# First FFN in chunk order 3, 2, 0, 1, with output projection, residual and norm placed inside the attention

### What does this kernel compute?

```python
def _L0_ffn_ref(x, ...):                     # x is norm(tokens) * (1 + cb) + sb
    x_mixed = _mix(x, mix_kernel)            # each token with its two neighbours
    h = einsum('bsd,pdm->bspm', x_mixed, W1) + b1            # 9 paths of 32
    stacked_paths = einsum('bspm,pmd->bspd', h, W2) + b2
    scores = tanh(x_mixed @ Wo1 + bo1) @ Wo2 + bo2
    weights = one_hot(argmax(scores), 9)
    collapsed = einsum('bspd,bsp->bsd', stacked_paths, weights)
    return _layernorm(x + collapsed, gamma, beta)

x = x + ga * attn0(h)                        # causal, 16 heads of 8
h = _layernorm(x) * (1 + cb) + sb
x = x + gb * ffn0(h)
h = _layernorm(x) * (1 + ca1) + sa1
x = x + ga1 * attn1(h)                       # linear attention in blocks of 32
x = x + gb1 * moe(...)                       # 8 experts
```

### What does the change do?

The FFN runs over `ffn_order` = 3, 2, 0, 1. The turn, projection, residual and statistics of chunks 3 and 2, and the turn of chunk 1, stand in the units of items 13 to 15 and use the ring's banks; those of chunks 1 and 0 stand around the first steps of the FFN. `attnT` is one buffer of 512 columns in place of four. In the sum's norm, three passes (subtract and scale; gamma; beta) and the addition to `X` become two `scalar_tensor_tensor` passes per tile, and beta is added to `X` by GpSimd. The cast of the hot rows goes to ScalarE. The turn and values of layer 1's chunk 0 stand behind the FFN's loop.

```diff
+        leaving = [c for g, c in items if g == GROUPS - 1]
+        ffn_order = [3, 2, 0, 1]
+        for s_, (at, steps) in enumerate(((first_unit[13], (4, 5, 9)), (first_unit[14], (3, 4, 7)),
+                                          (first_unit[15], (3,)))):
+            for what, k in zip(('attn', 'y', 'norm'), steps):
+                own.setdefault(at + k, []).append((what, s_))
+        norm_after = {first_unit[13] + 8: 0, first_unit[14] + 6: 1}
+        mix_after = first_unit[15] + 1
-                      + [('output', ITEMS - 1)])
+                      + [('y', 2), ('output', ITEMS - 1), ('attn', 3), ('y', 3), ('norm', 2), ('norm', 3)])
# GpSimd
+            def add_beta(s):
+                pool.wait_ge(nrm_ready, CH + s + 1)
+                xc = X[:, CT * leaving[s]:CT * leaving[s] + CT, :]
+                pool.tensor_tensor(xc, xc, gbg[:, 1:2, :].to_broadcast([P, CT, D]), ALU.add).then_inc(beta_added, 1)
...
+            rstd_of(CH + 2)
+            add_beta(0)
+            add_beta(1)
+            rstd_of(CH + 3)
+            add_beta(2)
+            add_beta(3)
# ScalarE, behind the attention
+            path_tanh(0)
+            copy_attn(3)
+            hidden(0)
+            modulate1(2)
+            mix_first(1)
+            cast_hot(0)
+            modulate1(3)
...
-                else:
-                    modulate2(0, 0, 0)
-                    copy_values(0)
+            modulate2(0, 0, 0)
+            copy_values(0)
# VectorE
+            def add_y(s):
+                dve.wait_ge(y_mm, s + 1)
...
+                stats_of(CH + s, x_row(t))
+            def norm_sum(f):
...
+                for i in range(CT):
+                    tmp = fsum[:, f % 2, i, :]
+                    ins = dve.scalar_tensor_tensor(tmp, tmp, mv[:, k % 2, i, 0:1], gbg[:, 0, :],
+                                                   ALU.subtract, ALU.mult)
...
+            def add_sum(f):
...
+                    ins = dve.scalar_tensor_tensor(row, fsum[:, f % 2, i, :], rstd[:, k % 2, i:i + 1], row,
+                                                   ALU.mult, ALU.add)
             best_path(0)
+            add_y(3)
+            mix_rest(1)
             copy_hot(0)
-            mix_rest(1)
+            norm1(3)
             for t in range(CH):
                 select(t)
+                if t >= 1:
+                    sum_stats(t - 1)
                 if t >= 2:
                     norm2(t - 2)
-                if t >= 1:
-                    sum_stats(t - 1)
...
+            norm2(CH - 2)
# TensorE
+            values(UNITS - 2)
+            project_out(2)
+            values(UNITS - 1)
+            pe.wait_ge(conv_ready, 1)
+            hidden_rows(0, 0)
+            turn_output(ITEMS - 1)
+            path_input(0)
+            turn_attn(3)
+            hidden_rows(0, 1)
+            hidden_rows(0, 2).then_inc(hid_mm, 1)
             path_scores(0)
+            project_out(3)
+            turn_norm(2)
             turn_hot(0)
...
+                if f + 1 < CH:
+                    paths(f + 1)
+                if f == 0:
+                    pe.wait_ge(hT_ready, 2 * CH)
...
+            turn2(0, 0)
+            project_values(0)
```

More of the change, by code:

```diff
@@ L244, in adaln_two_layers @@
         y_read = sem("y_read")
+        beta_added = sem("beta_added")
+        hot_cast = sem("hot_cast")
         conv_first = sem("conv_first")
@@ L421, in adaln_two_layers @@
                  for u in range(UNITS)}
+        leaving = [c for g, c in items if g == GROUPS - 1]
+        ffn_order = [3, 2, 0, 1]
+        assert leaving == [3, 2, 1, 0]
+        own = {}
+        for s_, (at, steps) in enumerate(((first_unit[13], (4, 5, 9)), (first_unit[14], (3, 4, 7)),
[4 more added lines that the diff above has]
+        mix_after = first_unit[15] + 1
         turns = {u: [('output', it) for it in range(ITEMS - 1) if first_unit[it + 1] + 2 == u]
-                 + [('maxima', it) for it in (found[u - 1] if u else [])] for u in range(UNITS)}
+                 + [('maxima', it) for it in (found[u - 1] if u else [])]
+                 + own.get(u, []) for u in range(UNITS)}
         assert all(len(f) < 2 for f in found.values())
@@ L437, in ring_bank, with last_in @@
             return HG + ring[e] % RING
+        def last_in(bank):
+            return [e for e in ring_order if ring_bank(e) == bank][-1]
         def head_rows(h, k):
@@ L684, in _ @@
                     later_constants()
-            for k in range(CH, 4 * CH):
-                if k == CH + 1:
+            def add_beta(s):
+                pool.wait_ge(nrm_ready, CH + s + 1)
+                xc = X[:, CT * leaving[s]:CT * leaving[s] + CT, :]
+                pool.tensor_tensor(xc, xc, gbg[:, 1:2, :].to_broadcast([P, CT, D]), ALU.add).then_inc(beta_added, 1)
+                pool.wait_ge(beta_added, s + 1)
+            rstd_of(CH + 2)
[4 more added lines that the diff above has]
+            add_beta(3)
+            for k in range(2 * CH, 4 * CH):
+                if k == 2 * CH:
                     pool.memset(vone[:, :, :, :, HD:HD + 1].rearrange("p b t h c -> p (b t h c)"), 1.0)\
@@ L791, in copy_item, with copy_attn, modulate1, mix_first @@
                 act.activation(oT[:, it % 2, :], ps[:, 7, :], ACT.Copy).then_inc(o_copied, 1)
+            def copy_attn(s):
+                act.wait_ge(at_turned, s + 1)
+                if s:
+                    act.wait_ge(y_mm, s)
+                act.activation(attnT, ps[:, ring_bank(('attn', s)), :], ACT.Copy).then_inc(at_ready, 1)
+            def modulate1(s):
+                act.wait_ge(tposed, CH + s + 1)
+                act.activation(hT[:, 1, 1 + CW * leaving[s]:1 + CW * leaving[s] + CW],
+                               ps[:, ring_bank(('norm', s)), :], ACT.Identity,
+                               bias=modc[:, 0, 2:3], scale=modc[:, 0, 3:4]).then_inc(hT_ready, 1)
+            def mix_first(f):
+                t = ffn_order[f]
+                act.wait_ge(hT_ready, CH + leaving.index(t) + 1)
+                if f >= 2:
+                    act.wait_ge(hid_mm, f - 1)
+                act.activation(cT[:, f % 2, :], hT[:, 1, 1 + CW * t:1 + CW * t + CW], ACT.Copy,
+                               scale=mixc[:, 1:2]).then_inc(conv_first, 1)
             maxima_rows(0)
@@ L798, in _ @@
                         maxima_rows(n)
+                    elif what == 'norm':
+                        modulate1(n)
                 if kb == 2 and it > 0:
                     copy_item(it - 1)
+                if u == first_unit[13]:
+                    act.wait_ge(w2_loaded, 16 * 12)
+                if u == mix_after:
+                    mix_first(0)
                 if u >= 3:
@@ L807, in _, with path_tanh, hidden @@
                        .then_inc(b_exped, 1)
+            copy_attn(2)
             copy_item(ITEMS - 1)
[L811 to L823, removed]
+            def path_tanh(f):
+                act.wait_ge(u_mm, f + 1)
                 act.activation(taug[0:DM, :], ps[0:DM, 7, :], ACT.Tanh, bias=bo1c[:, 0:1])\
                    .then_inc(t_ready, 1)
-                act.wait_ge(hid_mm, t + 1)
-                if t >= 1:
-                    act.wait_ge(hsel_ready, t)
+            def hidden(f):
+                act.wait_ge(hid_mm, f + 1)
+                if f >= 1:
+                    act.wait_ge(hsel_ready, f)
                 for g in range(NG):
@@ L831, in hidden, with cast_hot @@
                        .then_inc(hid_ready, 1)
+            def cast_hot(f):
+                act.wait_ge(hot_copied, f + 1)
+                act.activation(hsel[GR:GR + NP, 0, :], hotT[:, f % 2, :], ACT.Copy).then_inc(hot_cast, 1)
             def modulate2(which, t, bank):
@@ L846, in copy_values @@
                                ACT.Copy).then_inc(v2_ready, 1)
[L848 to L852, removed]
+            path_tanh(0)
+            copy_attn(3)
             hidden(0)
-            modulate(1, 2, 0, 1, 4)
+            modulate1(2)
             mix_first(1)
[L856 to L861, removed]
-                else:
-                    modulate2(0, 0, 0)
-                    copy_values(0)
[L865 to L868, removed]
+            cast_hot(0)
+            modulate1(3)
+            for f in range(CH):
+                if f + 2 < CH:
+                    mix_first(f + 2)
+                if f + 1 < CH:
+                    path_tanh(f + 1)
+                    hidden(f + 1)
+                act.wait_ge(ffn_mm, f + 1)
+                if f >= 2:
+                    act.wait_ge(ffn_read, f - 1)
+                act.activation(fsum[:, f % 2, :, :], ps[:, 6, :].rearrange("p (t d) -> p t d", t=CT), ACT.Copy)\
                    .then_inc(ffn_copied, 1)
+                if f + 1 < CH:
+                    cast_hot(f + 1)
+            modulate2(0, 0, 0)
+            copy_values(0)
             def copy_queries(t):
@@ L1081, in finish_item, with copy_attn, norm1, mix_rest @@
                    .then_inc(o_normed, 1)
+            def copy_attn(s):
```

(155 more changed lines are left out.)

18 lines of the change are left out of this document (9 added, 9 removed).

### What does the profiler show before the change?

One profiled execution on the slowest core, in us unless ns is written; L12 is line 12 of the kernel. 1 busy time (PEld: TensorE's weight loads), 2 busy tenths in 40 slices (PEclk: granted clock), 3 DMA queues, 4 the chain that ended last, 5 costly groups with the idle time before them and its releaser, 6 DMA issues.

```text
span 775.3 us, 17172 instructions
## 1 busy us (share of the span) xinstructions
PE 641.5 (83%) x6872; PEld 300.9 (39%) x6872; DVE 561.4 (72%) x1346; ACT 453.4 (58%) x875; POOL 154.7 (20%) x204
## 2 busy tenths in 40 slices
PE   4578988999998999899999999679768998624990
PEld 2443322333333333333332332426624555513880
DVE  6889899898888888888978652557877688630333
ACT  2512565777777776677778888333267878203430
POOL 7711010101011120010110111300112004452451
PEclk9957999999999999999999999969888999555996
DMA  4556800000600003200000000500000001003006
GB/s 130 148 146 122 203 1 1 3 1 1 121 4 1 2 1 78 47 2 1 1 2 1 2 2 1 232 14 1 0 2 3 3 3 32 19 17 74 25 28 176
DMA packets 32532, 31.99 MB, mean 41 GB/s; under 512 B 5124, under 2 KB 28812, under 8 KB 32196
## 3 DMA queue, kind: packets, MB, share of 16 engines
q1 hardware_dynamic: 29836, 27.77, 14.2%
q0 software_dynamic: 1792, 2.54, 1.1%
q10 hardware_dynamic: 824, 0.59, 0.3%
HBM read 20.64 MB, written 11.12 MB: 41 GB/s over the span
## 4 chain that ended last, share of the span: by engine, by line
PE 55%; DVE 26%; ACT 8%; issue 4%; DMA 2%; SPq 2%; POOL 2%; POOLq 0%; DVEq 0%; ACTq 0%
PE ps L1361 52%; DVE tmax L1051 11%; DVE KS L1187 3%; ACT pT L806 3%; SPq L469 2%; ACT QS L783 2%; DVE stats L946 2%; DVE nrm L960 1%; POOL slot_in_dram L702 1%; PE ps L1457 1%; ACT KS L885 1%; ACT KS L884 1%; DVE mv L951 1%; DMA KS<-picked_dram 1%; PE ps L1450 1%
## 5 line engine op out<-in xcount | busy, mean ns | idle before, releaser
L1051 DVE TENSOR_REDUCE tmax<-ps 128x1 f32<-128x512 f32 (+3 forms) x640 | 348.3, 602 | 56.2 <-PE ps L1361 52.4
L806 ACT ACTIVATE pT<-ps 128x512 f32<-128x512 f32 (+3 forms) x640 | 289.3, 546 | 120.4 <-PE ps L1361 119.2
L1361 PE MATMUL ps<-KS,QS 64*128 64x512 bf16 (+3 forms) x640 | 158.9, 366 | 31.9 <-DVE tmax L1051 18.0
L1361 PE MATMUL ps<-QS,KS 64*128 64x512 bf16 (+3 forms) x1280 | 164.9, 349 | 1.2 <-ACT pT L806 0.5
L1361 PE MATMUL ps<-pT,Vg 128*32 128x512 f32 (+3 forms) x1280 | 150.5, 543 | 2.2 <-ACT shared L791 1.8
L680 POOL TENSOR_SCALAR_AFFINE_SELECT pT<-pT 128x512 f32<-128x512 f32 x64 | 40.6, 634 | 385.1 <-ACT pT L806 384.9
L1361 PEld LDWEIGHTS ps<-KS,QS 64*128 64x128 bf16 x640 | 48.1, 94 | 171.6 <-DVE tmax L1051 132.1
L1361 PEld LDWEIGHTS ps<-QS,KS 64*128 64x128 bf16 x1280 | 63.6, 95 | 49.2 <-ACT pT L806 19.1
L1361 PE MATMUL ps<-causal,ident 64*128 64x64 bf16 (+1 forms) x512 | 49.7, 213 | 0.0
L610 POOL TENSOR_TENSOR rstd<-ve,neghalf 128x4 f32<-128x4 f32 x20 | 20.4, 1022 | 134.3 <-DVE ve L955 134.3
L1187 DVE SCALAR_TENSOR_TENSOR KS<-ps,KS 128x1024 f32<-128x1024 f32 x32 | 38.9, 1216 | 8.2 <-ACT KS L885 8.2
(11 more groups left out here) (205 smaller groups left out, 668.3 us busy)
## 6 DMA issues: line engine op xcount, KB each, us to landing
QS<-in_L_ffn_w_dram SPq DMA_DIRECT2D x2, 2048.0 KB, 10.4
qk_parts_dram<-shared SPq DMA_DIRECT2D x24, 128.0 KB, 2.6
KS<-qk_parts_dram SPq DMA_DIRECT2D x12, 192.0 KB
picked_dram<-zeros SPq DMA_DIRECT2D x1, 2048.0 KB, 17.9
KS<-picked_dram SPq DMA_DIRECT2D x8, 256.0 KB, 4.3
slot_in_dram<-zeros SPq DMA_DIRECT2D x1, 1320.0 KB, 12.5
QS<-qk_parts_dram SPq DMA_DIRECT2D x20, 64.0 KB
QS<-qk_parts_dram SPq DMA_DIRECT2D x6, 192.0 KB
```

Source lines behind the costliest of these rows:

```text
L806: act.activation(pT[:, u % 3, j, off:CW], ps[:, n % HG, off:CW], ACT.Exp, scale=SCALE)\
L1051: dve.tensor_reduce(tmax[:, it % 2, HG * qi + 2 * pr + o, kc:kc + 1], ps[:, ring_bank(('piece', 2 * a + o)), 0:piece_width(a)], AX.X, ALU. ...
L1361: return pe.matmul(o, lhsT, rhs, start=start, stop=stop, skip_group_check=True)
```

### How long did it take before?

| | |
|---|---|
| median of the timed runs | 779.61 us |
| the profiled execution: time / span | 777.0 / 775.3 us |
| busy: PE / DVE / ACT / POOL | 641.5 / 561.4 / 453.4 / 154.7 us |
| chain that ended last, by engine | PE 55%, DVE 26%, ACT 8%, issue 4% |
| last attention output written | 492.33 us |
| hot rows copied, chunks 0 to 3 (L1128) | 516.39, 527.47, 537.24, 548.63 us |
| one multiply or add of the sum's norm, 128x512 (L1148, L1149) | 0.69 us |
| four norm writes (L960), usual | 1.11 us |
| one `rstd` on POOL (L610) | 1.01 us |

### Faster or slower?

The edit cost 0.96% of the run time.

| | before | after |
|---|---|---|
| median of 16 runs each | 779.56 us | 787.49 us |
| ratio of the runs, 95% interval | | 1.0096 [1.0077, 1.0115] |
| profiled execution: time / span | 777.0 / 775.3 us | 788.8 / 787.1 us |
| busy: PE / DVE / ACT / POOL | 641.5 / 561.4 / 453.4 / 154.7 us | 651.9 / 559.1 / 455.2 / 160.7 us |

The kernel became 1.0% slower, where 9 us less was forecast. The mean granted clock of the new kernel's runs goes with their times: 0.915 at 780.8 us, 0.896 to 0.900 at 788 us.

A forecast was written before the change was run, and what follows sets the result against it. TensorE, mostly waiting on a serial chain after attention, and then VectorE were taken as limits in the rewritten stretch. 13.5 + 1.5 − 4.5 − 1.5 = 9 us off 779.6 gave 770.5 us, between 764 and 777.

The forecast's parts named there:

- The wait behind the attention goes: Between last attention output and first hidden matmul: chunks 3 and 2 move beside the last items; first masks from 516.8 to near 503 us.
- VectorE's delay by the new beta additions on GpSimd: Norm writes before the first masks: beside GpSimd's additions four take 4.28 us where 1.11 is usual; 2.5 us already subtracted.
- About 2 us for the work put into the attention: Last attention items: matmuls, copies and norms put into units TensorE fills (19.51 of 20 us) cost about 2 us, already subtracted.
- the gain of 13.5 us: Attention's end to first masks: about 13.5 us gained by the early chunks, after subtracting about 2 and 2.5 us of losses.
- 1 to 2 us gained in the FFN's steps by the fused norm and the cast on ScalarE: FFN chunks: VectorE sheds 1.3 and 0.4 us per chunk, so TensorE leads; 1 to 2 us more gained.
- 4 to 5 us for the tail behind the last select: Last select to query copy: chunk 0, third in the FFN, starts layer two; some 13 us replace 7.6, costing 4 to 5.
- 1.5 us for chunk 1, the last to be ready, when the second layer turns it: Layer two's third head: chunk 1, now last in the FFN, is turned behind its norm, costing 1.5 us.
- The strongest way to the other side: VectorE bursts among score maxima stall the bank ring, and chunk 0's tail idles TensorE into low clock: 783 us; slower 0.06.

### Why was the prediction wrong?

It forecast 770.5 us (764 to 777) and faster; measured were 787.49 us against 779.56 us. The main cause of the slowdown is the order 3, 2, 0, 1 against a second layer that starts with chunk 0 and goes on with chunk 1. When the last chunk of the FFN had been selected, VectorE and GpSimd still had to write statistics, two norms, the sum and two powers before chunk 0's rows could be turned for the second layer. With the second layer taking the rows in the order in which the FFN leaves them, the kernel took 771.5 us, 16.0 us less than the changed kernel and 1.0% less than the old one. That run computes the second layer on permuted rows; it is a price, not a version to ship. The second cause is the clock: with useless matmuls in two waits of TensorE the changed kernel took 779.2 us, 8.3 us less. Both edits together gave 763.4 us, so the two add up.

Step by step, with the stretches of the two profiled executions. Their marks are the last division of the attention, the "hot copies" (VectorE's copy of each chunk's chosen paths in the FFN, followed by the "masks", matmuls that spread it over the paths), and the "query copy" (ScalarE's first copy of layer 1's queries and keys). Between the 9 us less that were forecast and the 11.8 us more of this pair lie 20.8 us: 7.5 in the FFN's steps, 6.7 in the placement beside the attention, 2.3 in the tail, 2.6 behind it, and 1.7 before anything that was changed.

- **The wait behind the attention goes: right.** From the last attention division to the first hot copy 24.6 us became 9.0 us, 15.6 us less. The prediction had the first masks at 503 us from an attention that ends 2 us later; this stretch it had right within a microsecond. It had 2.5 us in it for VectorE's delay by the new beta additions on GpSimd; four norm writes took 3.25 us beside them and 1.1 us alone, 2.1 us more.
- **About 2 us for the work put into the attention: mis-sized, it measured 8.8 us.** With that work taken out again, the last stretch of the attention fell from 57.4 us to the 48.6 us of the old kernel. The prediction saw TensorE busy 19.51 of 20 us, and should have counted the work at its full duration: three turns of attention rows of 0.6 us, three projections of 1.2 us, two turns of norms of 0.6 us and one matmul of hidden rows of about 0.8 us are 7.4 us, and TensorE waited 1.24 us more for chunk 2's norm. An engine that is full pays for moved work in full. The first masks therefore ran at 512 us and not at 503 us, and the gain of 13.5 us was 6.8 us. (Three other kernels with this same attention took 58.7 us for the stretch, so the price is 8.8 to 10.2 us.)
- **1 to 2 us gained in the FFN's steps by the fused norm and the cast on ScalarE: failed, it measured 6.0 us lost.** The fused norm did save 1.0 us of VectorE in each chunk (1.3 were forecast), and the step that VectorE had limited shrank from 11.4 to 9.9 us. But the first two steps grew from 11.1 and 9.8 us to 14.3 and 14.1 us, as waits of TensorE of 3.6 and 2.2 us were each followed by a granted clock of 0.50, the lower of the two levels, under the densest matmuls of the stage. With matmuls in both waits the clock was 1.00 and the three steps took 30.9 us in place of 38.25 us, 1.3 us less than the old 32.2 us (at a clock of 0.95), which is in line with the forecast gain. The prediction had read the low clock of the old kernel as part of the wait that goes, and not asked what waits stay and what would run right behind them. The Trainium skill says in "TensorE: Matmul & The Clock Gate", section "HAM oscillation — how this bites in real kernels", that waits between bursts of matmuls let the engine be throttled, so that each burst starts cold; this case's trace agrees behind the first wait, with the 0.50 of 512 to 514 us, while behind the second the burst ran at 1.00 from 522 to 524 us before its clock fell.
- **4 to 5 us for the tail behind the last select: right in its mechanism, too small.** From the fourth hot copy to the query copy 15.0 us became 21.8 us, 6.8 us more. The chain from the last select to the query copy was put at 13 us and took 15.8 us. VectorE's and GpSimd's part was right (8.6 us forecast, 8.7 us measured). The rest took 7.0 us in place of 4.4 us, as the values and the projection took 5.5 us at the lower clock, where they took 3.0 us at the full one in the kernel with the second layer in the FFN's order. That the stretch is mainly the wait and not the clock was shown by filling these waits with matmuls as well: 777.4 us, with the tail still 20.6 us long.
- **1.5 us for chunk 1, the last to be ready, when the second layer turns it: right in its mechanism, too small in the profile.** Behind the query copy 4.1 us were lost; TensorE waited 3.8 us for that chunk's norm, and the clock was 0.50 behind. With only the first chunk taken early the kernel took 774.0 us: by the medians the later chunks account for 2.5 of the 16.0 us, by the stretch behind the query copy for 4.4 us. Which is right stays open.
- **The strongest way to the other side** named a stall of the PSUM banks that the score pieces share, and a tail that idles TensorE into its low clock. The tail was part of it; the main stretch of low clock was the FFN's first two steps, which it did not name, and the attention lost its time mainly to TensorE's own added matmuls.

The placement beside the attention, taken for itself, was a gain: undone, the kernel took 796.6 us, 9.1 us more (part of that is the serial form in which it was undone). With either of the two losses mended the rest of the change would at least have paid for itself.

The sum of the profiled pair is 1.7 + 8.8 − 15.6 + 6.0 + 6.8 + 4.1 = 11.8 us, and the medians differ by 7.9 us. How the difference is spread over these stretches in the other runs stays open, as only one execution of each kernel has a trace. It is not the same in each: in the kernel with only the first chunk taken early, the FFN's steps have the changed kernel's code and took 34.1 us in place of 38.25 us, as the low clock behind the 2.2 us wait lasted about 3 us there and 10 us here.

### What carries over to other kernels?

When a producer's order is turned round to start it earlier, look at what the next stage wants first: the chunk that gates the consumer should not be the last one produced, or the gain at one end is paid at the other. Work moved beside an engine that the windows show as full cost its whole duration here, so only the part beyond it was gained. And after shortening a wait of TensorE, ask what stands right behind the waits that are left: here two waits of 3.6 and 2.2 us made the following matmuls run at half clock, and cost 8.3 us together, more than their own length.

### What did the runs show of the hardware?

Six matmuls of 128x512 that compute nothing made the kernel 8.3 us faster, by keeping the granted clock at 1.00 over 32 us. Behind the wait of 2.2 us that ended at 521.6 us TensorE ran its matmuls at 1.00 until 524 us, and only then at the lower level, 0.50 until 534 us: here the fall came after the idle time, under a busy engine. In another execution with the same code in these steps the clock was at 1.00 again from 526 us on, and the steps took 34.1 us in place of 38.25 us.

Four norm writes on VectorE that usually take 1.1 us took 3.25 us while GpSimd added beta to X for 2.61 us. The Trainium skill, "SBUF — State Buffer", section "Who interferes with whom", says that such VectorE instructions can enter modes that use a pair of ports shared with GpSimd, and that the first to issue then holds the pair for its whole instruction; the durations here agree, but no run took the additions away.
